# Moving VectorE's output additions, first scores and fourth-group row statistics within the last phase

**Profile.** One profiled execution on the slowest core, in us unless ns is written; L12 is line 12 of the kernel. 1 busy time (PEld: TensorE's weight loads), 2 busy tenths in 40 slices (PEclk: granted clock), 3 DMA queues, 4 the chain that ended last, 5 costly groups with the idle time before them and its releaser, 6 DMA issues. The chain is left out here.

```text
span 385.5 us, 9544 instructions; the slowest of 8 cores (384.3 to 385.5 us)
## 1 busy us (share of the span) xinstructions
PE 364.9 (95%) x3758; PEld 326.5 (85%) x3758; DVE 278.4 (72%) x701; ACT 175.6 (46%) x410; POOL 127.4 (33%) x152
## 2 busy tenths in 40 slices
PE   8999999999999999998999999999999798898976
PEld 8889998989898899987787898897788797897875
DVE  4864634445867877969768866679988999576683
ACT  3535744574545457272524624442544362343231
POOL 2120122144453624324411110115534655524240
PEclk9999999999999999999999999999999999999989
DMA  7997501200111001010102011002000000101002
GB/s 195 243 175 202 193 9 54 63 1 4 61 61 53 14 3 40 24 63 1 63 2 62 3 63 61 2 3 61 2 1 3 2 3 2 43 3 43 2 0 83
DMA packets 9404, 18.90 MB, mean 49 GB/s; under 512 B 1936, under 2 KB 6544, under 8 KB 9360
## 3 DMA queue, kind: packets, MB, share of 16 engines
q1 hardware_dynamic: 9072, 18.04, 16.5%
q10 hardware_dynamic: 288, 0.26, 0.3%
HBM read 16.72 MB, written 1.57 MB: 47 GB/s over the span
## 5 line engine op out<-in xcount | busy, mean ns | idle before, releaser
L657 PE MATMUL psum<-h_hi,w_hi 128*128 128x256 f32 x288 | 84.6, 294 | 4.2 <-DVE x_all L1453 3.2
L660 PE MATMUL psum<-w_hi,h_hi 128*128 128x384 f32 x240 | 85.9, 359 | 1.8 <-DVE turned_or_lin L1464 1.2
L657 PE MATMUL psum<-h_hi,w_lo 128*128 128x256 f32 x288 | 81.5, 285 | 0.0
L657 PE MATMUL psum<-h_lo,w_hi 128*128 128x256 f32 x288 | 81.5, 285 | 0.0
L660 PE MATMUL psum<-w_lo,h_hi 128*128 128x384 f32 x240 | 80.4, 336 | 0.0
L660 PE MATMUL psum<-w_hi,h_lo 128*128 128x384 f32 x240 | 80.2, 336 | 0.0
L657 PEld LDWEIGHTS psum<-h_hi,w_hi 128*128 128x128 f32 x288 | 55.6, 193 | 12.2 <-issue 7.0
L657 PEld LDWEIGHTS psum<-h_lo,w_hi 128*128 128x128 f32 x288 | 55.5, 193 | 0.1
L657 PEld LDWEIGHTS psum<-h_hi,w_lo 128*128 128x128 f32 x288 | 55.4, 193 | 0.0
L660 PEld LDWEIGHTS psum<-w_hi,h_hi 128*128 128x128 f32 x240 | 45.0, 188 | 9.6 <-issue 5.8
L660 PEld LDWEIGHTS psum<-w_hi,h_lo 128*128 128x128 f32 x240 | 45.1, 188 | 0.0
(11 more groups left out here) (129 smaller groups left out, 694.5 us busy)
## 6 DMA issues: line engine op xcount, KB each, us to landing
w_raw<-w_all SPq DMA_DIRECT2D x16, 576.0 KB, 4.3
rows_all<-v_all SPq DMA_DIRECT2D x15, 192.0 KB, 8.5
w_raw<-w_all SPq DMA_DIRECT2D x9, 192.0 KB, 8.5
out<-x_all SPq DMA_DIRECT2D x8, 192.0 KB, 1.9
x_all<-x_in SPq DMA_DIRECT2D x3, 384.0 KB, 10.8
adjq<-adjs SPq DMA_DIRECT2D x1, 256.0 KB, 6.7
adjt<-adjs SPq DMA_DIRECT2D x1, 256.0 KB, 8.3
adj_n<-adjs SPq DMA_DIRECT2D x1, 256.0 KB, 8.1
```

What stands on the lines that cost most here:

```text
L657: mm = nc.tensor.matmul(dst, w[:, s_, c, o * P:(o + 1) * P], h[:, c, 0:GT], start=(k == 0), stop=(k == 3 * C - 1))
L660: mm = nc.tensor.matmul(dst, h[:, c, row:row + P], w[:, s_, c], start=(k == 0), stop=(k == 3 * C - 1))
```

**Starting point.**

- median of 3 runs: 387.44 us (387.22 to 387.86)
- the profiled execution: 387.31 us, its span 385.5 us on the slowest core
- spans of the eight cores: 384.3 to 385.5 us
- PE busy: 364.9 us (95%), 3758 matmuls
- DVE busy: 278.4 us (72%), 701 instructions
- ACT, POOL busy: 175.6 us (46%), 127.4 us (33%)
- granted TensorE clock, mean by core: 0.990 to 0.999

**Computes.**

```python
h = relu(layernorm(x))
q = (x @ Wq.T).reshape(B, N, 12, 32)
k = (x @ Wk.T).reshape(B, N, 12, 32)
v = (x @ Wv.T + bv).reshape(B, N, 12, 32)
a = einsum('bnhd,bmhd->bhnm', q, k) * SCALE + encoding_bias[:, None]
a = where(all(a == 0, axis=-1)[..., None], -inf, a)
a = nan_to_num(softmax(a, axis=-1))
o = einsum('bhnm,bmhd->bnhd', a, v).reshape(B, N, 384)
return o @ Wo.T + bo                      # and then x = x + this
```

**Modification.** Three VectorE orders change in the last phase. (a) In the body that leads into the phase (`to_att`), the scores of its first group are scaled and biased before the value rows of that group are taken. (b) In the bodies of the phase's first two groups, `a_add_x` of the first tile moves ahead of the second `a_top`, and that of the second tile to behind it, ahead of `a_absmax`; in the first group the second `a_nat` also moves ahead of the first `a_top`. The third group's body, whose successor is the last group, returns before these lines and keeps its order. (c) `stats_of` for the fourth group moves from the first group's body to the second's, between `a_absmax(g, 1)` and `a_sums(g, 1)`, and GpSimd's `norm_root` for it moves to between the two `a_weigh` of the second group.

```diff
--- before.py
+++ after.py
@@ -545,10 +545,10 @@
 
             def att3(g, F, X):
                 a_weigh(g, 0)
+                if g.p == 1:
+                    norm_root(X)
                 if g.i < LAST:
                     a_weigh(g, 1)
-                if ahead(g):
-                    norm_root(g + 3)
                 a_add(g, 0)
                 a_add(g, 1)
                 if F and not early(F):
@@ -1566,20 +1566,19 @@
                 a_sums(g, 1)
                 shift_of(X)
                 add_x(g + -1)
-                stats_of(g + 3)
                 split_h(F, 0, 1, 2)
                 a_keep_o(g, 0)
                 split_w_lo(g.i - 1)
                 a_nat(F, 0)
                 a_keep_o(g, 1)
                 a_biased(F, 0)
+                a_nat(F, 1)
                 a_top(F, 0)
-                a_nat(F, 1)
                 a_biased(F, 1)
+                a_add_x(g, 0)
                 a_top(F, 1)
+                a_add_x(g, 1)
                 a_absmax(F, 0)
-                a_add_x(g, 0)
-                a_add_x(g, 1)
 
             def att3(g, F, X):
                 if g.lead:
@@ -1588,14 +1587,14 @@
                 if not early(g):
                     a_sums(g, 0)
                     a_absmax(g, 1)
+                if g.p == 1:
+                    stats_of(X)
                 a_sums(g, 1)
                 if g.i == LAST:
                     last_weigh(g)
                     a_add_x(g + -1, 0)
                     a_add_x(g + -1, 1)
                 shift_of(X)
-                if ahead(g):
-                    stats_of(g + 3)
                 a_keep_o(g, 0)
                 if F:
                     split_h(F, 0, 1, 2)
@@ -1609,8 +1608,11 @@
                     a_top(F, 0)
                     a_nat(F, 1)
                     a_biased(F, 1)
+                    a_add_x(g, 0)
                     a_top(F, 1)
+                    a_add_x(g, 1)
                     a_absmax(F, 0)
+                    return
                 a_add_x(g, 0)
                 a_add_x(g, 1)
 
@@ -1663,8 +1665,12 @@
                 split_h(F, 0, 1, 2)
                 if ahead(g):
                     stats_of(g + 3)
-                a_nat(F, 0)
-                a_biased(F, 0)
+                if F.third:
+                    a_biased(F, 0)
+                    a_nat(F, 0)
+                else:
+                    a_nat(F, 0)
+                    a_biased(F, 0)
                 a_top(F, 0)
                 a_nat(F, 1)
                 a_biased(F, 1)
```

**Effect.** New time over old: 0.9906, so faster.

The changed kernel takes 383.71 us (median of 4 runs, 383.57 to 384.58), where the kernel before took 387.56 us beside it (median of 4, 387.22 to 387.86): 3.85 us less, a ratio of 0.9906 with a 95% interval of 0.9888 to 0.9923. The profiled execution took 383.64 us; the spans of its cores are 380.3 to 381.9 us (384.3 to 385.5 us before), the granted clock by core 0.995 to 1.0. Medians are over all executions; the ratios leave out three (407.54 us with the additions undone, 418.19 with the statistics undone, 414.98 of the kernel before on the second chip) in which some cores ran at a mean granted clock of 0.82 to 0.97.

What follows compares the result with a forecast made beforehand. The prediction took TensorE to set the last phase's pace, halting for PSUM banks that VectorE empties late. 387.44 less 3.2 (1.6 and 1.6) gave 384.2 us, stated as 384.3, in a range of 383.0 to 386.3.

Steps and rivals of the forecast that it cites:

- the two waits: TensorE's halts in the last phase before the next groups' projections, on banks VectorE empties late: 3.2 us, the longer 1.7.
- the output additions: Last phase: additions come ahead of a maximum and an absolute maximum; the second wait shrinks by nearly all its 1.7 us.
- Two gains, one in each of the first two groups: Last phase: earlier projections, about 2.2 us in the first group less 0.6 lost; 1.6 and 1.6 us kept, together 3.2.
- the earlier second output product: First group: second value rows come one maximum (0.95 us) earlier, so this product starts about 1.3 us earlier.
- The statistics, moved into 1.28 us of idle time that shrinks: About 1.5 us of VectorE work placed before the second sums; the second tile's weights then hold TensorE, losing 0.6 us.
- Scores with bias first: Phase's beginning: TensorE's halt at 303.2 to 306.7 us shortens, but VectorE has no idle time; counted nothing, or 0.2 us.
- The stretch at half clock behind the halt: Stretch at granted clock 0.51 behind the halt at 303.2 to 306.7 us, costing some 1.5 us; perhaps goes too.
- The way to a slower end: Moved waits bring two or three 1.2 GHz stretches, 1.5 us each, and statistics delay weights 1.5 us: 388.5 us; slower 0.04.

**Why the prediction was right, and where its sizes were off.**

The prediction gave 384.3 us, in a range of 383.0 to 386.3; the kernel took 383.71 us. The phase's groups are called first to fourth here; the prediction called the two waits those before the second and third group's projections, and they stand before the third's and the fourth's, which changes no term of it.

**The main cause: the output additions.** In the last phase TensorE could not begin the projections of the third and the fourth group until VectorE had emptied the bank of the output product, and VectorE did two reductions of 0.95 and 0.94 us first. With the additions moved ahead of them, and nothing else, the kernel took 384.00 us where the kernel before took 388.25 us on the same chip (ratio 0.9889, interval 0.9861 to 0.9917), and TensorE reached the fourth group's projections 3.61 us earlier; with the whole change it is 3.93 us. The whole change with only the additions put back took 387.72 us (ratio 1.0005, 0.9995 to 1.0016). So this part is enough for nearly the whole gain, and without it the time shows none; in the trace 0.74 us are left without it on a core at full clock. The rule behind it, that matmuls into a bank have to be held by semaphores until its reader is done, is in the Trainium skill, "PSUM — Partial Sum Buffer", under "PSUM bank collisions raise a hardware error"; the traces agree in that the third group's first matmul starts at 326.95 us, 0.05 us after the addition's end.

**Two gains, one in each of the first two groups, 1.6 us each after losses: the mechanism was right, both terms were too small.** The prediction kept 1.6 us for each group, 3.2 us in all. In the traces the first group brings 2.07 us (2.59 less 0.52 lost) and the second 1.86, together 3.93. The term that was mis-sized most is the first group's: 2.59 us are won there, 2.2 were forecast. They are made up as follows: 1.65 us from the additions alone; 0.16 more with the second value rows ahead of the maximum, and scores with bias first, beside them; 0.78 from the row statistics that no longer stand in VectorE's way (with the statistics alone put back, that much was lost and a halt of 0.75 us before the first output product was back). The forecast counted 1.3 us for the earlier second output product, which came 1.73 us earlier (23.67 us after the first scores, where it was 25.40); it did not follow the halt before the first product. The value rows' own effect was not measured apart. In the second group the additions alone are worth 1.86 us, where the recorded halt was 1.71 us and 1.6 were kept.

**The statistics, moved into 1.28 us of idle time that shrinks, hold up the second tile's weights and cost 0.6 us: right in what it costs, while the idle time was gone altogether.** With the statistics alone put back, VectorE's second sums follow the work before them without a break, so nothing was left to fill, and in the changed kernel the statistics delay those sums by 1.4 us, their own length. TensorE had room for most of that: it halts 0.47 us before the second tile's weights, and at the third group's first scores its lead has shrunk from 2.59 to 2.07 us. What the move of the statistics wins in the first group and loses in the second leaves 0.25 us by the trace. By the ratios it is 0.8 us (0.9914 against 0.9894), with intervals that overlap; whether there is more than the trace shows stayed open.

**Scores with bias first bring nothing, or 0.2 us: right on a core at full clock, and so was its reason.** The halt of 1.75 us at 303 us shrank to 0.27 us, with 0.60 us new behind it for the bank of the value rows and 0.52 us at 312.6 us for the queries. Put back alone, this order gave 383.92 us, and on a core at full clock the third group started 26.17 us after the phase's first scores, against 26.15. VectorE is busy without a break there and ends its work for the next normalized rows (negb) 13.2 us after the first scores in either order. The stretch at half clock behind the halt also went, as the prediction allowed; in the kernel with this order put back it costs 0.32 us at the third group on a core that has it. In the kernel before it costs nothing (28.74 us with it on core 1, 28.77 without it on core 3), since the halt before the first output product is 0.38 us on the one and 0.75 on the other and takes it up. So its 1.5 us were never to be had in full.

**The way to a slower end, through new stretches at the lower clock, did not come about** with this change: the one stretch that it has in the last phase, in the third group, the kernel before has too, and it costs 0.8 us in both. But that way is real: with the additions put back and the rest kept, a halt of 2.5 us brought a stretch on five of eight cores and 1.49 us on the path of one of them, and with it undoing the additions cost 4.35 us in the time of the slowest core (387.72 against 383.37 on the same chip), where a core at full clock shows 3.19 us.

**What to carry to other kernels.**

When two engines alternate over a few PSUM banks, look for reductions and other work on SBUF that stand ahead of the instruction that empties a bank: each one can become a halt for TensorE (two reductions of 0.9 us each stood behind halts of 1.5 and 1.7 us here). Test each part of a reordering by its effect on the next point where TensorE waits: a halt of 1.5 us removed ahead of a stretch that VectorE bounds was worth 0.02 us, and one of 1.71 us ahead of matmuls that nothing else held up was worth 1.86. Idle time into which work is moved shrinks when the change speeds up the engine that caused it; here 1.28 us shrank to nothing. Read the slowest core's time beside a core at full clock, since a stretch at the lower clock on some cores can hide a gain of 0.7 us.

**What the runs showed of the hardware.**

The granted clock fell on some cores and not on others behind the same halt. In the kernel before, from 306.7 to 310.1 us after a halt of 1.75 us, it was 0.59 on core 1 and 0.51 on core 2, but 1.00 on cores 3, 4 and 7. The halts of 1.52 and 1.71 us later in the phase were followed by full clock on all eight, but with the halt of 1.68 us in the third group it fell again, on cores 0, 2, 5 and 7. At the lower level the 256-column matmuls start 0.21 us apart, as here on core 3 of the kernel with the additions undone (start us, us):

```profile
329.05 0.42 PE L657 MATMUL psum<-h_hi,w_hi 128*128 128x256 f32 x1
329.26 0.41 PE L657 MATMUL psum<-h_lo,w_hi 128*128 128x256 f32 x1
```

At the upper level they start 0.12 us apart, as here on core 1 of the changed kernel, where 40 steps from 346.60 to 351.40 us take 4.80 us:

```profile
351.04 0.28 PE L657 MATMUL psum<-h_hi,w_lo 128*128 128x256 f32 x1
351.16 0.28 PE L657 MATMUL psum<-h_hi,w_hi 128*128 128x256 f32 x1
```

The Trainium skill, "TensorE: Matmul & The Clock Gate", section "Wait — 56ns, not 53.3ns?", has starts of back-to-back matmuls N / 1.2 GHz apart at the lower clock, which is 213 ns for 256 columns, and N / 2.4 GHz plus about 2.5 ns at the upper one, which is 109 ns. The trace agrees for the first; for the second it shows 0.12 us, about 10 ns more, in a stream with a weight load for every matmul (3758 of each), and the measurement decides here.
